# Modulation inside the first attention phase, and banks of their own for the first batches

**Profiler page.** One profiled execution on the slowest core, in us unless ns is written; L12 is line 12 of the kernel. 1 busy time (PEld: TensorE's weight loads), 2 busy tenths in 40 slices (PEclk: granted clock), 3 DMA queues, 4 the chain that ended last, 5 costly groups with the idle time before them and its releaser, 6 DMA issues. The chain is left out here.

```text
span 2242.9 us, 29738 instructions
## 1 busy us (share of the span) xinstructions
PE 1893.0 (84%) x10573; PEld 776.7 (35%) x10573; DVE 1352.3 (60%) x2590; ACT 1212.8 (54%) x1686; POOL 577.0 (26%) x668
## 2 busy tenths in 40 slices
PE   4469999998848999999999965888989984788887
PEld 3222333332214444444444421222323321344443
DVE  1458888888724535435544422777777782677672
ACT  1337888876633324323323223777778874556553
POOL 2366777662210000000000013111111101234443
PEclk9769999999968999999999986999999996799999
DMA  3313444444252000000000013333333304322310
GB/s 114 66 42 90 123 101 110 98 107 118 71 182 102 20 1 20 20 11 10 20 20 1 11 34 65 57 67 67 67 67 57 58 11 156 104 94 98 119 38 19
DMA packets 111713, 147.90 MB, mean 66 GB/s; under 512 B 11858, under 2 KB 95172, under 8 KB 109508
## 3 DMA queue, kind: packets, MB, share of 16 engines
q1 hardware_dynamic: 111556, 145.77, 24.9%
HBM read 100.34 MB, written 45.14 MB: 65 GB/s over the span
## 5 line engine op out<-in xcount | busy, mean ns | idle before, releaser
L733 DVE TENSOR_REDUCE A_M<-A_SM 128x1 f16<-128x512 f32 x1024 | 652.4, 685 | 173.1 <-PE A_SM L920 169.9
L527 ACT ACTIVATE A_P<-A_ST 128x1024 f32<-128x1024 f32 x512 | 523.0, 1024 | 140.4 <-PE A_ST L933 137.8
L920 PE MATMUL A_SM<-A_KT,A_QS 48*128 48x512 f16 x1024 | 358.1, 404 | 89.8 <-DVE A_M L733 78.7
L1286 PE MATMUL B_PA<-B_Hh,B_wh 128*128 128x512 f16 x1024 | 388.1, 379 | 0.0
L1286 PE MATMUL B_PA<-B_Hl,B_wh 128*128 128x512 f16 x1024 | 388.1, 379 | 0.0
L1190 ACT ACTIVATE B_af<-B_PA,B_sv 128x512 f32<-128x512 f32 x192 | 132.0, 687 | 355.9 <-PE B_PA L1286 355.8
L933 PE MATMUL A_ST<-A_QS,A_KT 49*128 49x512 f16 x1024 | 307.3, 394 | 0.2
L948 PE MATMUL A_AV<-A_P,A_V 128*32 128x512 f32 x2048 | 279.7, 619 | 5.9 <-ACT A_P L527 5.0
L920 PEld LDWEIGHTS A_SM<-A_KT,A_QS 48*128 48x128 f16 x1024 | 81.7, 94 | 429.0 <-DVE A_M L733 360.0
L1251 DVE TENSOR_SCALAR B_Hh<-B_af 128x512 f16<-128x512 f32 x128 | 57.9, 452 | 269.7 <-ACT B_af L1190 269.7
L1146 POOL TENSOR_TENSOR B_hl<-B_hf,B_hh 128x512 f16<-128x512 f32 x16 | 18.5, 1155 | 548.0 <-ACT B_hh L1173 548.0
(11 more groups left out here) (270 smaller groups left out, 3284.7 us busy)
## 6 DMA issues: line engine op xcount, KB each, us to landing
D_w_st<-in_we_dram SPq DMA_DIRECT2D x16, 1024.0 KB, 4.9
qk<-A_tr SPq DMA_DIRECT2D x62, 256.0 KB, 2.4
A_KT<-qk SPq DMA_DIRECT2D x96, 128.0 KB, 4.7
A_QS<-qk SPq DMA_DIRECT2D x96, 128.0 KB, 5.2
A_w_st<-in_w_ffn_dram SPq DMA_DIRECT2D x32, 352.0 KB, 3.4
w_hi<-A_f_hi SPq DMA_DIRECT2D x32, 176.0 KB, 3.3
w_lo<-A_f_lo SPq DMA_DIRECT2D x32, 176.0 KB, 3.5
B_wl<-w_lo SPq DMA_DIRECT2D x1, 5632.0 KB, 25.7
```

The costliest lines, as they stand in the source:

```text
L527: nc.scalar.activation(P[:, st, 2 * pair:2 * pair + 2, :], ST[:, u % 2, :, :], ACT.Exp, scale=1.0 / math.sqrt(HD)).then_inc(exp_s, 1)
L733: nc.vector.tensor_reduce(M[G % 2][:, tt, o:o + 1], SM[:, n % 2, :], AX, ALU.max, negate=True).then_inc(max_s, 1)
L920: nc.tensor.matmul(SM[:, n % 2, :], QS[b % 2][r, 2 * g + pair, tt * 128:tt * 128 + 128], KT[b % 2][r, 2 * g + pair, :], start=True, stop=T ...
L1286: ins = nc.tensor.matmul(out, a, c, start=start and kt == 0 and n_ == 0, stop=stop and kt == kts[-1] and n_ == len(ops) - 1)
```

**Old kernel.**

- Time, median of 3 runs: 2246.45 us (2242.44 to 2246.89)
- Profiled execution, its own time: 2244.64 us
- Span of the profile: 2242.9 us
- Mean granted clock of TensorE: 0.925 of full speed
- Busy: PE, DVE, ACT, POOL: 84%, 60%, 54%, 26%

**Task.**

```python
mod = (silu(c) @ wmod).reshape(8, 6, 1, 256)          # sa, ca, ga, sb, cb, gb
ga = sign(ga) * max(|ga|, 0.25)                        # gb too
# layer 0, x [8, 512, 256] f32
h = layernorm(x) * (1 + ca) + sa
x = x + ga * attention0(h)     # 16 heads of 16; rms-normed, rotated q and k; softmax(q k / 4 + 1) v; @ wproj
h = layernorm(x) * (1 + cb) + sb
x = x + gb * mlp0(h)           # ternary weights: silu gate, two 1024x1024 layers with gelu, down to 256
# layer 1, its own c and wmod
h = layernorm(x) * (1 + ca) + sa
x = x + ga * attention1(h)     # biases on q, k, v; heads scaled by their mean norm and a gate, @ Wo, mean
h = layernorm(x) * (1 + cb) + sb
x = x + gb * experts(h)        # 8 experts of 256 -> 1024 -> 256, gelu, next_w, gelu
```

**Modification.**

- The setup phase is gone. Its loads, the silu, the matmuls and the arithmetic of the modulation vectors are issued inside attention 0, in three parts: scale and shift of the first half of layer 0, the rest of layer 0, and layer 1. The weights lie in P, which holds no exponentials yet; the results pass through banks that are not used yet.
- In both attention phases, jobs of batch 0 (and QK of batch 1 in attention 0) get banks of their own, which belong to ST, SM and AV later, and three orders of turns replace the single one. Waits guard the first use of those banks by the stream.
- The jobs of batches 0 to 4 (attention 0) and of batch 0 (attention 1) get other slots. In attention 0, H of batch 0 now stands behind QK of batch 1 and ahead of its V, and two of the four rotations of batch 1 (ROT, HI, LOW) stand ahead of V and two behind it; batch 1's statistics stand behind batch 0's split in both phases.
- In attention 0 the maximum of a weight part is taken three slots after its split instead of one, VectorE takes the projection's result after the two maxima of a slot instead of ahead of them, and the transposed maxima (MT) are made before the value products of a slot instead of after them. The table AT is not changed.

`out(name, n)` and `done(name, n)` are the semaphore and the count at which a job's bank has been read out, or its matmuls are done. The diff, cut to its core:

```diff
-EARLY0 = [placed(-140, dict(STAT=(0, 0, 0, 0), AGG=1, ROOT=2, XN=(3, 3, 3, 3), T0=4, T1=6, HH=(5, 7), HL=(6, 8),
-                            QK0=10, QK1=12, QK2=14, QK3=16, V0=18, V1=20, SUM=(12, 14, 16, 18), VAR=(14, 18), RMSG=(14, 18),
-                            INV=(15, 19), ROT=(15, 15, 19, 19), HI=(16, 17, 20, 21), LOW=(17, 18, 21, 22)))
-          | placed(-46, dict(H0=0, H1=1, H2=2, H3=3, HIGH=(4, 4, 4, 4, 5, 5, 5, 5), LOWS=(6, 6, 6, 6))),
-          placed(-135, dict(STAT=(0, 0, 0, 0), AGG=1, ROOT=2, XN=(3, 3, 3, 3)))]
-EARLY1 = [{}, {}]
+EARLY0 = [placed(-140, dict(STAT=(0, 0, 0, 0), AGG=1, ROOT=2, XN=(3, 3, 3, 3), T0=4, T1=5, HH=(5, 6), HL=(6, 7),
+                            QK0=10, QK1=11, QK2=12, QK3=13, V0=14, V1=15, SUM=(12, 13, 15, 15), VAR=(13, 15), RMSG=(13, 15),
+                            INV=(14, 17), ROT=(16, 16, 17, 17), HI=(17, 18, 19, 20), LOW=(18, 19, 20, 21),
+                            H0=30, H1=31, H2=32, H3=33, HIGH=(36, 36, 36, 36, 37, 37, 37, 37), LOWS=(38, 38, 38, 38))),
+          placed(-140, dict(STAT=(10, 10, 10, 10), AGG=11, ROOT=11, XN=(16, 16, 16, 16), T0=21, T1=23, HH=(22, 24), HL=(23, 25),
+                            QK0=25, QK1=26, QK2=27, QK3=28, V0=40, V1=42, SUM=(29, 29, 34, 35), VAR=(30, 34), RMSG=(31, 35),
+                            INV=(32, 37), ROT=(33, 36, 48, 50), HI=(37, 39, 128, 133), LOW=(38, 40, 129, 134),
+                            H0=137, H1=139, H2=140, H3=141, HIGH=(143, 143, 144, 144, 145, 145, 146, 146), LOWS=(147, 147, 148, 148))),
+          placed(-140, dict(STAT=(35, 35, 36, 36), AGG=37, ROOT=37, XN=(41, 41, 41, 41), T0=44, T1=46, HH=(45, 47), HL=(46, 47))),
+          placed(-140, dict(STAT=(127, 128, 130, 131), AGG=132, ROOT=133, XN=(135, 136, 138, 139))),
+          dict(STAT=(4, 5, 6, 6))]
+EARLY1 = [placed(-140, dict(STAT=(0, 0, 0, 0), AGG=1, ROOT=2, XN=(3, 3, 3, 3), T0=4, T1=5, HH=(5, 6), HL=(6, 7),
+                            QK0=10, QK1=11, QK2=12, QK3=13, V0=14, V1=15, HIGH=(18, 18, 18, 18, 19, 19, 19, 19), LOWS=(20, 20, 20, 20)))]
+MOD_AT = (-138, -134, -106)
+OWN_BANK = {("T0", 0): "X", ("T1", 0): "AV", ("V0", 0): "SM0", ("V1", 0): "SM1"} | {(f"QK{i}", 0): f"ST{i}" for i in range(4)}
+OWN_BANK0 = OWN_BANK | {(f"QK{i}", 1): f"ST{i}" for i in range(4)} | {(f"H{i}", 0): ("X", "AV", "SM0", "SM1")[i] for i in range(4)}
 STAGE_AT = [PAIRS * (i // 4) + (20, 22, 25, 27)[i % 4] for i in range(4 * B)]
 
 
 def attention(nc, layer, d, keep):
 
...
     assert len(jobs) == B * len(names) + B * NG
-    count = {job: i for i, (p, job) in enumerate(sorted(jobs.items()))}
-
-    def upto(name, n):
-
-        return count[name, n] + 1
+    shared = [job for p, job in sorted(jobs.items()) if job not in own]
+    early = [job for p, job in sorted(jobs.items()) if job in own and job[0][0] != "H"]
+    turned = [(f"H{i}", 0) for i in range(4)]
 
...
+        ones = sb("ones", [128, 128]) if L0 else None
         f_in = w_st[:, :, :].rearrange("p k n -> p (k n)")[:, 0:2 * FW].rearrange("p (k n) -> p k n", k=2)
 
         ro_v = P[:, 0, 0:2, :]
-        tr_first = [P[:, 1, k, :].bitcast(F16).rearrange("p (f t) -> p f t", f=FT) for k in range(2)]
+        wm = P[:, 1:TT, :, :].rearrange("p s j t -> p (s j t)").rearrange("p (l k n) -> p l k n", l=2, k=FT)
+        tr_first = [P[:, 0, 2 + k, :].bitcast(F16).rearrange("p (f t) -> p f t", f=FT) for k in range(2)]
 
         ST, SM = pb("ST", [128, 2, 2, T]), pb("SM", [128, 2, T])
         AV, X = pb("AV", [128, T]), pb("X", [128, T])
@@ in attention(): order of the banks @@
 
+        def turn_of(name, n):
+
+            for order, done_sem, out_sem in ((shared, job_done, job_out), (early, early_done, early_out), (turned, turned_done, turned_out)):
+                if (name, n) in order:
+                    return done_sem, out_sem, order.index((name, n)) + 1
+
+        def done(name, n):
+
+            done_sem, out_sem, k = turn_of(name, n)
+            return done_sem, k
+
+        def out(name, n):
+
+            done_sem, out_sem, k = turn_of(name, n)
+            return out_sem, k
+
+        banks = {"X": X[:, :], "AV": AV[:, :], "SM0": SM[:, 0, :], "SM1": SM[:, 1, :]}
+        banks |= {f"ST{i}": ST[:, i // 2, i % 2, :] for i in range(4)}
+
+        def bank(name, n):
+
+            return banks[own.get((name, n), "X")]
+
+        mod_part = ((0, 0, 4, ST[:, 0, 0, 0:4 * B]), (0, 4, 12, SM[:, 1, 0:8 * B]), (1, 0, 12, AV[:, 0:12 * B]))
+
         def rotations(n, tt):
 
@@ SyncE @@
+            def load_modulation(i):
+                l, m0, m1, to = mod_part[i]
+                sp.dma_start(wm[:, l, :, m0 * 128:m1 * 128], d["wmod"][l, :, m0 * 128:m1 * 128].rearrange("(k p) n -> p k n", p=128)
+                             ).then_inc(wm_ld[i], 16)
+
+            if L0:
+                sp.dma_start(cc[:, :, :, :], d["c"].rearrange("l (k p) b -> p l k b", p=128)).then_inc(c_ld, 16)
             sp.dma_start(xt[:, :, :], d["x_tok"][0, :, :].rearrange("(t p) c -> p t c", p=128)).then_inc(xt_ld, 16)
+            if L0:
+                load_modulation(0)
             sp.dma_start(w_st[:, :, :], d["wqkv"].rearrange("(k p) n -> p k n", p=128)).then_inc(w_ld, 16)
             if L0:
+                load_modulation(1)
                 sp.dma_start(wp_st[:, :, :], d["wproj"].rearrange("(k p) n -> p k n", p=128)).then_inc(wp_ld, 16)
                 sp.dma_start(rope[:, :, :, :], d["rope"].rearrange("(t p) a d -> p t a d", p=128)).then_inc(tab_ld, 16)
                 sp.dma_start(g16[:, :], d["g_rms"].partition_broadcast(128)).then_inc(tab_ld, 16)
-                for n in range(2):
-                    sp.dma_start(xT[n][:, :, :], d["x_feat"][n, :, :].rearrange("(f p) t -> p f t", p=128)).then_inc(xT_ld[n], 16)
             else:
                 sp.dma_start(bf[:, :], d["bqkv"][2 * C:3 * C].unsqueeze(0)).then_inc(b_ld, 16)
...
+                if L0 and p == slots_of("XN", 0)[0] + 2:
+                    load_modulation(2)
+                if L0 and p == 0:
+                    for n in range(2):
+                        sp.dma_start(xT[n][:, :, :], d["x_feat"][n, :, :].rearrange("(f p) t -> p f t", p=128)).then_inc(xT_ld[n], 16)
@@ ScalarE @@
         def _(act):
+            if L0:
+                act.wait_ge(c_ld, 16)
+                nc.scalar.activation(cs[:, :, :, :], cc[:, :, :, :], ACT.Silu).then_inc(silu, 1)
             nc.scalar.preload_act_table_set("natural_log_exp_and_others")
...
                         act.wait_ge(h_low, FT * (n - 1) + f + 1)
+                    elif L0 and f == 0:
+                        act.wait_ge(gated, 1)
                     sc, bi = mod[:, layer, n, 2 + f:3 + f], mod[:, layer, n, f:f + 1]
-                    nc.scalar.activation(hf[:, f, :], X[:, :], ACT.Identity, bias=bi, scale=sc).then_inc(job_out, 1)
+                    nc.scalar.activation(hf[:, f, :], bank(name, n), ACT.Identity, bias=bi, scale=sc).then_inc(out(name, n)[0], 1)
                 elif name[:2] == "QK" and L0:
                     tt = int(name[2])
@@ VectorE @@
 
+            def modulation(i):
+
+                l, m0, m1, src = mod_part[i]
+                dve.wait_ge(mod_mm, i + 1)
+                nc.vector.tensor_copy(mod[:, l, :, m0:m1].rearrange("p b m -> p m b"), src.rearrange("p (m b) -> p m b", b=B)
+                                      ).then_inc(mod_moved, 1)
+                dve.wait_ge(mod_moved, i + 1)
+                n = (0, 1, 10)[i]
+                for a in (1, 4):
+                    if m0 <= 2 * a < m1:
+                        scale = mod[:, l, :, 2 * a:2 * a + 2]
+                        nc.vector.tensor_scalar(scale, scale, 1.0, None, ALU.add).then_inc(gated, 1)
+                        n += 1
+                for a in (2, 5):
+                    if not m0 <= 2 * a < m1:
+                        continue
+                    gate, sign = mod[:, l, :, 2 * a:2 * a + 2], cc[:, l, :, :].rearrange("p f b -> p b f")
+                    dve.wait_ge(gated, n)
+                    nc.vector.tensor_scalar(sign, gate, 0.0, 2.0, ALU.is_ge, ALU.mult).then_inc(gated, 1)
+                    nc.vector.scalar_tensor_tensor(out=gate, in0=gate, scalar=-1.0, in1=gate, op0=ALU.mult, op1=ALU.max
+                                                   ).then_inc(gated, 1)
+                    dve.wait_ge(gated, n + 2)
+                    nc.vector.tensor_scalar(gate, gate, 0.25, 1 / WS if (l, a) == (0, 2) else 1.0, ALU.max, ALU.mult
+                                            ).then_inc(gated, 1)
+                    dve.wait_ge(gated, n + 3)
+                    nc.vector.scalar_tensor_tensor(out=gate, in0=sign, scalar=-1.0, in1=gate, op0=ALU.add, op1=ALU.mult
+                                                   ).then_inc(gated, 1)
+                    n += 4
+
             def maximum(n):
 
                 if not 0 <= n < 16 * B * NG:
...
-                if name[0:1] == "P":
-                    out_of_bank(name, n)
                 G = group_at(p, 16)
...
```

(94 more changed lines are left out.)

138 lines of the change are left out of this document (34 added, 104 removed).

**Forecast.** It placed the gain before each attention phase's first exponential, where single chains run and TensorE idles most. Start of attention 0 (58), stream (5) and attention 1 (11) sum to 74 us less: 2172 us, range 2145 to 2205.

**After the run.** Faster: a run takes 2.3% less time than it did.

The changed kernel took 2191.48 us, median of 4 runs (2190.86 to 2194.7), against 2244.44 us for the kernel before in the same session: ratio 0.9767, 95% interval 0.975 to 0.9784, so about 53 us less. The span of its profile is 2189.8 us, of before 2242.9.

The account below looks back on a forecast made before the run.

Parts of the forecast that it names:

- 58 from the start of attention 0: Attention 0 before its first exponential: that exponential comes near 101 us instead of 159, 58 us gained including setup's 32.
- The setup's time is gained whole, since the modulation runs under the statistics.: Start of attention 0: first load near 1 us instead of 33.55, modulation running under the statistics; 32 us gained.
- Batch 0's rotation ends at 47 to 49 us, its reloads of q and k near 68.: Attention 0's start: by durations seen, batch 0's rotation ends at 47 to 49 us and its reloads near 68.
- Raw scores near 76, first exponential 25 us later.: Attention 0: batch 1's second rotation and batch 2's root let raw scores start near 76 us, first exponential near 101.
- 5 us from VectorE's waits in the stream.: Attention 0's stream: VectorE idles 16.1 us for the weight low part and 10.8 for the projection; 5 us counted.
- 11 us in attention 1.: Attention 1: no wait for batch 1's root, six bank turnarounds fewer, earlier reloads; an estimated 11 us gained.
- That it could end slower, by rotations of batch 1 inside the stream.: Prologue work only moves, GpSimd's batch 1 rotations stall transposes, later maxima hold weight buffers: about 2255 us; slower, chance 0.02.

**Why the prediction was right in direction and short in three terms.**

The prediction was 2172 us (2145 to 2205), 74 us less than before: 58 from the start of attention 0, 5 from its stream and 11 from attention 1. Measured were 2191.48 us, 53 less. The main cause of the gain is the start of attention 0: its first exponential comes at 110.57 us instead of 158.95, 48.4 of the 53.1 us by which the span shrank. With the modulation put back as a phase of its own the kernel took 2219.25 us (first exponential 25.5 us later), and with only the jobs of batches 1 to 4 put back in their old slots 2203.38 us (first exponential 15.3 us later).

The start of the raw scores, 51.2 us earlier, adds up: 32.7 us because there is no setup phase ahead; 6.8 us lost again because the modulation now stands in the way inside; 6.8 us because batch 0's rotation ends earlier in its phase (last float16 high half done 41.9 us after the phase begins, with the modulation outside, against 48.7 before), by its own banks and because the reciprocal root of batch 1's variance ("root") no longer stands ahead of batch 0's low half on GpSimd; 18.5 us because batch 1's projections fill the time of batch 0's rotation and only two of its rotations stand ahead of its values (from batch 0's last high half to raw scores 33.0 us, with the modulation outside, against 51.5; putting the slots back gave 17.3). How the 6.8 us of batch 0 divide between the banks and the root was not tried.

Point by point:

- *The setup's time is gained whole, since the modulation runs under the statistics.* This step failed. Its first part does run there (6.75 to 10.3 us, ready before the first transposed rows). The second, 6.8 us of TensorE, delays the first projections (they begin 20.1 us into the phase, 17.4 with the modulation outside), and the third, 6.3 us, holds back VectorE's fourth sum of squares of batch 1 and with it GpSimd's second rotation by 3.34 us. Moved seven slots later, the third part alone gave 2.4 us back at the raw scores (80.19 instead of 82.56).
- *Batch 0's rotation ends at 47 to 49 us, its reloads of q and k near 68.* Right to 0.3 us: its last high half was done at 46.7, its last low half at 47.9, and the last reload was issued at 67.5.
- *Raw scores near 76, first exponential 25 us later.* The mechanism was right, the size off: 82.56, and 28.0 us later. The stall above is 2.4 of the 6.6 us. The rest lies behind batch 2's root, which GpSimd had done at 76.9: the 2.07 us of its normalised rows on ScalarE and then its two transposes with their readouts, 3.6 us from 78.99 to 82.56, which the prediction does not name.
- *The 28.0 us from raw scores to first exponential, 25.2 before.* The granted clock of TensorE was 0.56 of full speed in this stretch against 0.66 before. Before, it was full for the first 1.1 us, rose to full again at 148.5, in the middle of a projection (matmuls of 0.63 us became 0.38), and fell at 155.4; here it stood at 0.50, the 1.2 GHz level, until 104.2 and was full for 3.4 us. The two projections in the stretch took 2.74 us each against 2.18 and 1.47, so about 1.8 of the 2.8 us are those matmuls at the lower level; the rest was not traced. The modulation is not the reason: with it as a phase of its own the stretch took 27.8 us at 0.56, and with batches 1 to 4 in their old slots 26.0 us at 0.63. Nor did the 7.44 us of idle TensorE ahead of batch 1's last values (67.6 to 75.0) bring the level down: it had fallen at 63.2, 4.5 us into the third part's eight-column matmuls. The Trainium skill says, in "TensorE: Matmul & The Clock Gate" (Part 1), that the gate sits at half until TensorE has been busy; the trace agrees in that 512-column matmuls of batch 1's projections, which began at 49.38, followed each other every 0.43 us up to 53.0 us, at a granted clock of 0.50, and every 0.21 to 0.22 after, at 1.00. It does not bear this out at 63.2 us, where the level fell although those 48 matmuls followed each other without a gap. (Up to 25.6 us the profile gives a clock of 1.00 while such matmuls came every 0.43 us; there the spacing is what counts.)
- *5 us from VectorE's waits in the stream.* Wrong: first to last exponential took 473.0 us, 471.4 before, and 473.3 with the three moves inside the stream undone (2193.16 us). The waits for the weight part and the projection did shrink, from 16.1 to 3.1 and from 10.8 to 4.1 us, and TensorE's wait for VectorE's row maxima with them, from 30.9 to 17.9 us. But the same moves made new waits, which the prediction put at nothing: the transposed maxima now stand ahead of the value products on TensorE, and the projection is read out of their common bank later, so TensorE waited 11.5 us for that readout and 4.8 us for ScalarE's readouts, in places where it had made value products before. From the start of a projection's first half to that of its second it took 5.54 us at one such place (268.85 to 274.39) and 4.11 at the same place before (316.31 to 320.42). VectorE's longer wait for raw scores (66.2 us, 46.8 before) is the echo of this. What the later maximum of the weight part is worth alone was not tried.
- *11 us in attention 1.* Wrong, 1.6 measured, and no more than 4.0 in the three other kernels with the same attention 1. Raw scores did start 7.0 us earlier in the phase (44.9 us into it against 51.9), but the first exponential only 1.6 (75.9 against 77.5; 73.5 to 75.0 in the other three). First, raw scores wait for the reload of q and k from DRAM in any case (7.90 us of idle TensorE), and the first reload was issued only 7.6 us earlier (29.5 us into the phase against 37.1), although batch 0's last values were read out 10.4 us earlier (28.6 against 39.0). Second, the load of batch 2 is now issued behind the 12 reloads, at 1317.17, and VectorE gets it at 1328.39, where its statistics stand ahead of the row maxima: 3.21 us of stall at the third raw score. With those statistics two slots later the stall was gone and the stretch from raw scores to the first exponential 27.3 us long instead of 31.0; why it is still 1.7 us longer than before was not tried. The Trainium skill says, in "DMA: Bandwidth & Descriptors" (Queues, rings and completion order), that descriptors of a queue are consumed in ring order on each DMA engine; the trace fits that: 11.2 us from issue to use here, 3.8 (1363.72 to 1367.53) for the same load in the kernel before, where it went out ahead of the reloads.
- *That it could end slower, by rotations of batch 1 inside the stream.* Did not happen: first to last exponential took 473.0 us after and 471.4 before. One stall is new there: VectorE waited 2.7 us for a store of batch 1's features before it could overwrite them, and TensorE 2.5 us for VectorE.

Sum of what was predicted and what came: 58, 5 and 11 against 48.4, -1.6 and 1.6 us, and 4.7 us between and behind these stretches, which no term foresaw: 2.3 from the last exponential of attention 0 to the start of attention 1 (1.1 to 2.3 in all seven kernels with the change: 698.5 to 699.8 us against 700.9; why was not tried), 0.6 in attention 1's stream, where the transposed maxima stand ahead of the value products as well, and 1.8 behind it. Stretches of one and the same code differ by more: first to last exponential of attention 0 took 467.1 to 477.8 us over five kernels whose stream there is the same. So the -1.6 of the stream and the 0.6 and 1.8 cannot be told from nothing.

**What to carry to other kernels.**

Work moved under a serial prologue is free only on engines and in places of the order where nothing on the chain follows it; find the chain first and put each piece into an idle stretch that the trace shows. When a wait shrinks and another wait of the same engine grows by as much, look at the engine it now waits for: here TensorE gained 13.0 us at one wait and lost 16.3 at two new ones that the same change had made. Undo moves one by one, as several undone together can cancel. An earlier start of one step is worth what the next gate (here a reload and a load queued behind it) lets through, and for gains of a few us places in the timeline tell more than medians.

**What the runs showed of the hardware that was not expected.**

TensorE's granted clock was 0.50 of full speed, the 1.2 GHz level, from 63.2 to 104.2 us. It fell while the third part of the modulation ran, 48 eight-column matmuls without a gap between them, and it did not rise from 82.56 to 95.4 us, while TensorE issued two 512-column matmuls about every 1.4 to 1.5 us. The windows of the changed kernel (stretch, its length, busy and count of TensorE, its weight loads, VectorE, ScalarE and GpSimd, then granted clock, DMA share, GB/s):

```profile
58.70:65.00 6.30, 6.25 (x49) 6.27 (x50) 1.78 (x3) 0.00 (x0) 5.82 (x9) 0.86 0.99 243
65.00:67.60 2.60, 2.60 (x13) 1.51 (x10) 2.30 (x13) 0.00 (x0) 0.08 (x1) 0.50 1.12 137
82.56:98.00 15.44, 12.72 (x25) 2.46 (x24) 12.72 (x27) 2.67 (x4) 14.11 (x15) 0.50 0.00 0
```

So TensorE can look busy in a profile and still run at half speed: its busy share was 0.99 in the first of these windows, in which the level fell, and 0.82 in the last.
